# Square roots of four norms on GpSimd, a bias as a matmul, and a new order of the stages

### What is the reference?

```python
x = x + retention(layernorm(x))            # 16 heads of 8, decay mask, then a group norm per feature
x = x + block_sparse_mlp(layernorm(x))     # 4 of 16 blocks of 32 hidden units; + b2 at the end
x = x + latent_attention(layernorm(x))     # causal softmax, 16 heads, rope, output weight W_O
x = x + experts(layernorm(x))              # top 2 of 8 experts, a capacity for each

def layernorm(x, eps=1e-5):
    return (x - mean(x)) / sqrt(var(x) + eps)
# group norm of the retention: (y - mu) * rsqrt(var + eps) * weight + bias, over the whole sequence
```

### Which lines change?

The inverse square roots go from VectorE to GpSimd, as one power with the exponent -0.5. Each layer norm becomes two stages, `var` (statistics, on VectorE, then the power on GpSimd) and `norm` (subtract and multiply, on VectorE); the group norm is split likewise, into `gn_var` and `gn_affine`. Each norm has statistics of its own. The bias b2 is added by a matmul of a row of ones with a row of b2, which opens the accumulation of the MLP's output; GpSimd's addition on the residual goes. The weighted attention sums get a buffer of their own instead of sharing xn3 with the rows to be scattered, so `sums` no longer waits for the scatter of the sequence before; the wait stands at norm 3 now. ScalarE runs one Silu on a single element before the experts. GpSimd's fills of the setup are put behind its stages of pass 0. The list of the stages is written anew for all passes: `project` moves from the end of a pass to the start of the next one, as does `norm2`, and most others change places.

```diff
@@ def stage_order():
-        (f, "lanes"), (t, "clamp", 7), (a, "turn2"), (t, "att", 9), (t, "weigh", 5), (f, "kv", 0), (t, "clamp", 8),
-        (a, "latents"), (t, "weigh", 6), (a, "rope"), (t, "weigh", 7), (f, "kv", 1), (f, "score", 0),
-        (a, "relay_k", 0), (a, "relay_q", 0), (t, "weigh", 8), (f, "score", 1), (a, "relay_k", 1), (a, "relay_q", 1),
-        (t, "clamp", 9), (f, "sum", 0), (f, "score", 2), (f, "sum", 1), (f, "kv", 2), (f, "score", 3),
...
-        (f, "out", 3), (n, "turn0"), (a, "weigh", 4), (f, "mlp_add"), (f, "norm2"), (t, "route"), (n, "project"),
-        (a, "copy_sums", 0)]
+        (t, "copy_sums", 0), (a, "norm2"), (f, "project"), (t, "att", 9), (t, "clamp", 8), (t, "weigh", 5),
+        (t, "clamp", 9), (f, "lanes"), (a, "turn2"), (t, "weigh", 6), (a, "latents"), (t, "weigh", 7), (a, "rope"),
+        (t, "weigh", 8), (f, "score", 0), (t, "weigh", 9), (t, "copy_sums", 1), (f, "kv", 0), (a, "relay_q", 0),
+        (t, "sums", 0), (t, "sums", 1), (a, "relay_k", 0), (f, "kv", 1), (f, "score", 1), (a, "relay_k", 1),
+        (f, "sum", 0), (f, "kv", 2), (t, "output"), (f, "score", 2), (f, "sum", 1), (t, "var3"), (f, "score", 3),
...
+        (f, "mlp_add"), (n, "turn0"), (f, "var2"), (t, "route")]
@@ buffers
-        o_tm = xn3
+        o_tm = sb("o_tm", [TOK, NT, D])
@@ GpSimd
-            def best(b):
-                pool.wait_ge(xn_ready[1], b + 1)
-                G.tensor_tensor(xr[:], xr[:], b2[:].unsqueeze(1).to_broadcast([TOK, NT, D]), ALU.add)\
-                 .then_inc(bias_added, 1)
+            def root(k, x, y):
+                def stage(b):
+                    pool.wait_ge(var_ready[k], b + 1)
+                    G.tensor_tensor(y, x, minus_half[:, 0:y.shape[1]], ALU.pow).then_inc(root_ready[k], 1)
+                return stage
@@ ScalarE, before the experts
+            act.wait_ge(fence_r, 2)
+            S.activation(silu_table[:], silu_table[:], ACT.Silu)
@@ TensorE, mlp_out
                 if k == 0:
                     open_bank(b, "y0")
+                    PE.matmul(bank("y0"), one_row[:], b2[:], start=True, stop=False)
...
-                                  start=(k == 0 and j == 0),
+                                  start=False,
@@ VectorE
-            def rsqrt(link, y, x, a):
-                link(V.tensor_scalar(y.bitcast(i32), x.bitcast(i32), -0.5, float(0x5F3759DF), ALU.mult, ALU.add))
-                for _ in range(3):
-                    link(V.tensor_tensor(a, y, y, ALU.mult))
-                    link(V.scalar_tensor_tensor(out=a, in0=a, scalar=-0.5, in1=x, op0=ALU.mult, op1=ALU.mult))
-                    link(V.scalar_tensor_tensor(out=y, in0=a, scalar=1.5, in1=y, op0=ALU.add, op1=ALU.mult))
+            def variance(k, src):
+                def stage(b):
...
+                    steps.link(ins)
+                    V.tensor_scalar(nv[:, k, :], mv[:, k, :, 1], EPS, None, ALU.add).then_inc(var_ready[k], 1)
+                return stage
+            def norm(k, dst, src):
+                def stage(b):
+                    v.wait_ge(root_ready[k], b + 1)
+                    if k == 3:
+                        v.wait_ge(fence_g, 3 * b + 1)
+                    for j in range(NT):
+                        ins = V.tensor_scalar(dst[:, j, :], src[:, j, :], mv[:, k, j, 0:1], ny[:, k, j:j + 1],
+                                              ALU.subtract, ALU.mult)
+                    ins.then_inc(xn_ready[k], 1)
+                return stage
@@ sums (VectorE)
-                if u == 0:
-                    v.wait_ge(fence_g, 3 * b + 1)
```

More of the change, by code:

```diff
@@ L100, in stage_order @@
     return [
-        (f, "lanes"), (t, "clamp", 7), (a, "turn2"), (t, "att", 9), (t, "weigh", 5), (f, "kv", 0), (t, "clamp", 8),
-        (a, "latents"), (t, "weigh", 6), (a, "rope"), (t, "weigh", 7), (f, "kv", 1), (f, "score", 0),
-        (a, "relay_k", 0), (a, "relay_q", 0), (t, "weigh", 8), (f, "score", 1), (a, "relay_k", 1), (a, "relay_q", 1),
-        (t, "clamp", 9), (f, "sum", 0), (f, "score", 2), (f, "sum", 1), (f, "kv", 2), (f, "score", 3),
-        (t, "weigh", 9), (f, "sum", 2), (t, "sums", 0), (t, "copy_sums", 1), (t, "sums", 1), (a, "relay_q", 2),
@@ L106, in stage_order @@
[L106 to L110, removed]
@@ L111, in stage_order @@
-        (f, "relu", 0), (a, "att", 6), (n, "norm0"), (f, "hidden", 2), (a, "clamp", 4), (f, "relu", 1),
-        (f, "relu", 2), (a, "weigh", 2), (a, "weigh", 3), (a, "att", 7), (a, "clamp", 5), (f, "out", 0),
-        (f, "hidden", 3), (f, "out", 1), (f, "out", 2), (f, "relu", 3), (a, "clamp", 6), (a, "att", 8),
-        (f, "out", 3), (n, "turn0"), (a, "weigh", 4), (f, "mlp_add"), (f, "norm2"), (t, "route"), (n, "project"),
-        (a, "copy_sums", 0)]
+        (t, "copy_sums", 0), (a, "norm2"), (f, "project"), (t, "att", 9), (t, "clamp", 8), (t, "weigh", 5),
@@ new lines, in stage_order @@
+        (t, "clamp", 9), (f, "lanes"), (a, "turn2"), (t, "weigh", 6), (a, "latents"), (t, "weigh", 7), (a, "rope"),
+        (t, "weigh", 8), (f, "score", 0), (t, "weigh", 9), (t, "copy_sums", 1), (f, "kv", 0), (a, "relay_q", 0),
+        (t, "sums", 0), (t, "sums", 1), (a, "relay_k", 0), (f, "kv", 1), (f, "score", 1), (a, "relay_k", 1),
+        (f, "sum", 0), (f, "kv", 2), (t, "output"), (f, "score", 2), (f, "sum", 1), (t, "var3"), (f, "score", 3),
+        (f, "sum", 2), (a, "relay_q", 1), (a, "att", 0), (f, "sum", 3), (a, "values"), (t, "norm3"), (a, "att", 1),
@@ new lines, in stage_order @@
+        (a, "relay_k", 2), (f, "gn_moments"), (a, "clamp", 0), (a, "weigh", 0), (t, "turn3"), (f, "gn_var"),
+        (a, "take"), (a, "relay_k", 3), (f, "gn_affine"), (a, "clamp", 1), (t, "gate"), (f, "gn_apply"),
+        (a, "att", 2), (a, "weigh", 1), (f, "var1"), (a, "relay_q", 2), (a, "att", 3), (f, "norm1"), (a, "clamp", 2),
+        (a, "relay_q", 3), (f, "turn1"), (a, "clamp", 3), (a, "att", 4), (f, "router"), (f, "best"),
+        (f, "hidden", 0), (a, "weigh", 2), (a, "att", 5), (f, "hidden", 1), (a, "clamp", 4), (a, "weigh", 3),
@@ L118 @@
+        (f, "drop"), (f, "relu", 0), (a, "att", 6), (f, "relu", 1), (n, "var0"), (f, "out", 0), (f, "hidden", 2),
+        (a, "att", 7), (f, "relu", 2), (a, "clamp", 5), (a, "clamp", 6), (f, "out", 1), (a, "clamp", 7),
+        (f, "hidden", 3), (f, "relu", 3), (a, "weigh", 4), (a, "att", 8), (n, "norm0"), (f, "out", 2), (f, "out", 3),
+        (f, "mlp_add"), (n, "turn0"), (f, "var2"), (t, "route")]
 ORDER = stage_order()
@@ L180, in uses_before @@
     return b * per_pass + (first + within - (FIRST_LOOP - SHIFT[name]) * per_pass)
-PASS_STEPS = 103
+PASS_STEPS = 48
 def network(nc, io, out):
@@ L231, in network @@
         w1, b1 = sb("w1", [D, HID0]), sb("b1", [D, 4])
-        w2, b2 = sb("w2", [D, 4, D]), sb("b2", [TOK, D])
+        w2, b2 = sb("w2", [D, 4, D]), sb("b2", [1, NT * D])
+        one_row = sb("one_row", [1, TOK])
         w_qk, w_v = sb("w_qk", [D, Q_COLS + D]), sb("w_v", [D, D])
@@ L245, in network @@
         xnT, xnT0 = sb("xnT", [D, T]), sb("xnT0", [D, T])
[L246 to L249, removed]
+        stats, mv = sb("stats", [TOK, 4, NT, 6]), sb("mv", [TOK, 4, NT, 2])
+        nv, ny, minus_half = sb("nv", [TOK, 4, NT]), sb("ny", [TOK, 4, NT]), sb("minus_half", [TOK, NT])
+        silu_table = sb("silu_table", [1, 1])
+        gstats, gvar, groot = sb("gstats", [D, 6]), sb("gvar", [D, 1]), sb("groot", [D, 1])
         gstat, gsum = sb("gstat", [D, 2]), sb("gsum", [D, 2])
@@ L337, in network @@
         xn_ready = [sem(f"norm{k}_ready") for k in range(4)]
+        var_ready, root_ready = ([sem(f"{name}{k}_ready") for k in range(5)] for name in ("var", "root"))
         qT_ready = sem("qT_ready")
@@ L341, in network @@
         state_ready, chunk_done = sem("state_ready"), sem("chunk_done")
-        bias_added = sem("bias_added")
         gstat_ready, gaff_ready, drop_ready = sem("gstat_ready"), sem("gaff_ready"), sem("drop_ready")
@@ L348, in network @@
         route_ready = sem("route_ready")
+        fence_r = sem("fence_r")
         fence_g, scattered = sem("fence_g"), [sem(f"scattered{k}") for k in range(TOPE)]
@@ L416, in network @@
                       (w_router[:], io["w_router"]), (b_router[:], io["b_router"]), (w1[:], io["w1"]), (b1[:], io["b1"]),
-                      (w2[:], io["w2"].rearrange("(m p) d -> p m d", m=4)), (b2[:], io["b2"]), (iota[:], io["c_iota"]),
+                      (w2[:], io["w2"].rearrange("(m p) d -> p m d", m=4)), (b2[:], io["b2"][0:NT, :].rearrange("j d -> (j d)").unsqueeze(0)), (iota[:], io["c_iota"]),
                       (w_qk[:, Q_COLS - ROPE:Q_COLS], io["wkr"][:, 0:ROPE]),
@@ L506, in _ @@
         def _(pool):
+            G.memset(minus_half[:], -0.5).then_inc(fence_r, 1)
+            G.memset(silu_table[:], 0.0).then_inc(fence_r, 1)
+            pool.wait_ge(fence_r, 2)
             G.memset(v_lanes[:], 0.0).then_inc(lanes_zeroed, 1)
@@ L553, in route_rows @@
```

(72 more changed lines are left out.)

### Where does the old version spend its time?

The page is one execution under the profiler, slowest core; times in us unless marked ns, Lnnn a source line. Parts: engine busy times, 40 slices in busy tenths (PEclk is TensorE's granted clock), DMA queues, the critical chain, the costliest instruction groups (busy, mean ns, idle before and its releaser), DMA issues. The chain is left out here.

```text
span 933.2 us, 16772 instructions
## 1 busy us (share of the span) xinstructions
PE 708.9 (76%) x5748; PEld 436.5 (47%) x5748; DVE 546.7 (59%) x1839; ACT 362.8 (39%) x543; POOL 206.3 (22%) x204
## 2 busy tenths in 40 slices
PE   3567698898888877977888797787788338878870
PEld 2344354545464544545455454544443226666750
DVE  3646657775768667776866867675444323323342
ACT  3014465346235515643561464353343003323330
POOL 4000100010401221040122104011202133554562
PEclk9969799959967997999799799978755559989995
DMA  7700000000000000000000000000000123453346
GB/s 228 305 12 1 12 1 2 12 12 2 23 11 11 11 12 22 0 23 11 11 9 14 22 0 24 13 1 10 27 1 10 59 64 91 123 184 102 115 151 197
DMA packets 33927, 45.31 MB, mean 49 GB/s; under 512 B 6826, under 2 KB 22967, under 8 KB 33760
## 3 DMA queue, kind: packets, MB, share of 16 engines
q1 hardware_dynamic: 22096, 27.86, 9.4%
q0 software_dynamic: 4608, 8.42, 2.8%
q10 hardware_dynamic: 7184, 8.53, 2.6%
HBM read 22.62 MB, written 23.29 MB: 49 GB/s over the span
## 5 line engine op out<-in xcount | busy, mean ns | idle before, releaser
L652 ACT ACTIVATE pt<-ps 128x2048 f32<-128x2048 f32 x80 | 150.2, 1878 | 153.2 <-PE ps L882 153.2
L882 PE MATMUL ps<-qkaT 12*128 12x128 f32 (+3 forms) x1024 | 119.6, 581 | 34.8 <-issue 13.5
L529 POOL TENSOR_TENSOR xr<-xr,b 128x512 f32<-128x512 f32 x8 | 31.0, 3881 | 296.9 <-DVE xn L1098 296.9
L568 POOL DMA_INDIRECT y_rows<-pt,to_row x80 | 78.8, 985 | 75.6 <-ACT pt L702 55.8
L908 PE MATMUL ps<-pt,vv 128*32 128x128 f32 (+3 forms) x1024 | 95.1, 495 | 0.2 <-DVE pt L1220 0.2
L1219 DVE SCALAR_TENSOR_TENSOR pt<-pt,causal 128x1024 f32<-128x1024 f32 (+1 forms) x80 | 82.5, 1032 | 18.1 <-ACT pt L652 16.8
L1125 DVE TENSOR_TENSOR probs<-ps,decay 128x2048 f32<-128x2048 f32 x32 | 73.3, 2292 | 29.9 <-PE ps L762 29.9
L882 PEld LDWEIGHTS ps<-qkaT 12*128 12x128 f32 x1024 | 51.2, 240 | 69.6 <-issue 48.5
L1321 DVE TENSOR_TENSOR pt<-pt,ps 128x320 f32<-128x320 f32 x64 | 31.3, 489 | 83.2 <-ACT pt L709 83.2
L547 POOL DMA_INDIRECT queue_x<-xn,put_at x64 | 71.6, 1119 | 21.9 <-issue 21.9
L732 PE MATMUL ps<-ident,xn 128*128 128x128 f32 x160 | 31.0, 328 | 43.2 <-DVE xn L1098 27.5
(11 more groups left out here) (182 smaller groups left out, 1184.3 us busy)
## 6 DMA issues: line engine op xcount, KB each, us to landing
queue_x<-pt ACTq DMA_DIRECT2D x10, 524.0 KB, 8.5
pt<-queue_x SPq DMA_DIRECT2D x16, 327.5 KB, 3.0
y_rows<-pt SPq DMA_DIRECT2D x8, 512.0 KB, 4.9
x_in<-in_x SPq DMA_DIRECT2D x8, 256.0 KB, 2.8
x_mid<-xb SPq DMA_DIRECT2D x8, 256.0 KB, 2.0
pt<-in_w_eg SPq DMA_DIRECT2D x16, 128.0 KB, 2.6
pt<-in_w_eu SPq DMA_DIRECT2D x16, 128.0 KB, 3.1
pt<-in_w_ed SPq DMA_DIRECT2D x16, 128.0 KB, 2.1
```

What stands on the lines that cost most here:

```text
L568: pool.indirect_dma_start(y_rows[n // NE][:, :], bass.IndirectOffsetOnAxis(ap=to_row[:, n, j:j + 1], axis=0), yq[:, n % YBUF, j, :], None, ...
L652: S.activation(pt[:, n % SLOTS_PT, :, :].rearrange("p g c -> p (g c)"), quad, ACT.Exp, scale=QK_SCALE)\
L882: m = PE.matmul(ps[:, 4 + g, col:col + T - t0], kaT[r, k, tile_of(c)], qaT[r, k, t0:T], start=True, stop=True)
```

### How long did it take before?

| what | value |
|---|---|
| time, median of 3 runs | 931.64 us |
| the profiled execution: its time, its span | 935.02 us, 933.2 us |
| TensorE matmuls busy | 708.9 us (76%) |
| VectorE busy | 546.7 us (59%) |
| ScalarE busy | 362.8 us (39%) |
| GpSimd busy | 206.3 us (22%) |
| one pass of the loop: from one row count addition of GpSimd (L541), at 318.78 us, to the next, at 401.05 us | 82.3 us |
| GpSimd's bias addition (L529), 8 of them | 31.0 us, 3881 ns each |
| GpSimd's addition on 128x4 (L541), 8 of them | 1.6 us, 198 ns each |
| GpSimd in a pass, from its row count addition (318.78 us) to the last fence behind the scatter (332.81 us) | 14.0 us |
| the first addition of epsilon on VectorE (L1095), at 5.33 us, while GpSimd fills buffers | 3.87 us (mean of the 32: 286 ns) |

### Faster or slower?

The edit saved 3.0% of the run time.

The kernel after takes 913.8 us (median of 4 runs, 905.3 to 925.77), the kernel before 933.55 us in the same comparison. The ratio is 0.9695, with a 95% interval from 0.9603 to 0.9787: faster by about 3%. A time given here is the median of all runs of a kernel, a ratio compares only the runs within 1.5% of the kernel's fastest, and the runs of the kernel after fall into two groups, 905 us at a mean granted TensorE clock of 0.872 and 922 to 926 us at 0.849 to 0.852: its median stands between them, and the ratio and the profile (905.64 us, span 903.8 us) are of the first. By the two medians alone the gain is 2.1%.

What follows compares the result with a forecast made beforehand. No engine was taken to fill the pass; what bounds it is how late VectorE's and ScalarE's answers reach TensorE. 931.6 - 16 (loop) - 3 (filling) - 2 (drain, table) = about 911 us; predicted 912 us, range 892 to 930.

Steps and rivals of the forecast that it cites:

- the size of the loop's gain: Loop's stages: new order puts other work between waiting pairs, about 2 us a pass net of the added matmul, 14 to 16 us.
- The start: Filling ahead of the loop: begins earlier, as GpSimd's fills beside the first addition of epsilon (3.87 us) come later; 3 us.
- the drain with the table load: End of the kernel: the drain and the table loaded ahead together give 2 us.
- the sum: Whole kernel: 931.6 - 16 - 3 - 2 = about 911 us, for loop, filling, and drain with table load.
- three pairs of producer and consumer: TensorE's waits over seven passes: ScalarE's kT copy 12.1 us, GpSimd's q_dec 10.3 us, VectorE's decay products 7.4 us.
- The relief itself: VectorE: three groups of tiny operations leave, 60.3 us; with first steps and idle time between, about 75 us, 9 us a pass.
- The bias matmul: TensorE: one added 512-column matmul a pass, at most about 0.65 us; GpSimd's bias addition (31.0 us) goes.
- The power: GpSimd: five small powers a pass, one estimated at about 1 us, signals included, with other work put into the gap.
- The rival that roots would stand behind the scatter: GpSimd: roots queue behind the row scatter, 14 us a pass; passes 2 us longer, about 945 us; slower by over 1%: 0.10.

### Why the time came out as predicted, and which steps didn't hold

The forecast was 912 us, within 892 to 930, and the median is 913.8 us. The direction holds, and the size of the loop's gain. The start came out on the wrong side, and the drain with the table load measured 16.8 us in place of 2. That the time stands within 2 us of the forecast is luck: the median lies between runs of 905 us and runs of 922 to 926 us. In the profiled executions (935.02 and 905.64 us) the spans differ by 29.4 us, where the sum had 21. In what follows "the start" is the time up to GpSimd's first row count addition, "the five passes" are those from there to the sixth such addition, "the fifth pass" is the last of them, in which the hardware loop has ended, and "the drain" is the two passes behind it.

**The main cause** is two things. In the passes, the new order and the relief of VectorE from the Newton steps gain only together: the five passes went from 413.0 to 399.9 us. With all the parts but the old order, the kernel took 931.98 us (ratio 0.9956, interval to 1.0004); with the new order and the roots on VectorE, bias and shared buffer as before, 987.41 us (ratio 1.0592); with both, 913.8 us (ratio 0.9695). The 987.41 us contain four stops of VectorE, 12.2 us in all, which neither kernel has; but the start and the fifth pass, where nothing stops, were also 11.1 and 8.6 us longer than in the kernel before. The second thing is the drain, 15.2 us shorter, most of it by the attention sums' own buffer: with that buffer alone undone the two drain passes took 99.6 us in place of 87.9 us, 11.7 us more. The start was 5.9 us shorter in that run, for a reason that stays open, so that its profiled execution was longer by 7.3 us; its ratio rose from 0.9695 to 0.9866.

**The loop: right in size, and wrong in part of its reason.** The step said that VectorE's busy time matters less than when its answers reach TensorE, that the new order puts other work between three pairs of producer and consumer, and that this is worth 2 us a pass, 14 to 16 us in all. Measured were 2.6 us a pass, 13.1 us over five passes, and nothing over the passes ahead of them (+0.5 us). But of the three waits one vanished (q_dec, 10.3 us over seven passes), one halved (decay products, 7.4 to 3.8 us) and one stayed (the kT copy, 12.1 to 12.5 us), and as others came in front of the same matmuls, TensorE's idle time there went only from 31.6 to 29.9 us. The largest fall was at a wait that the step didn't name: in front of the attention scores of the third sublayer, from 24.5 to 13.6 us over those seven passes, most of it the wait for ScalarE's exponentials (11.3 to 2.6 us). That is the order's work: with all the other parts and the old order this wait measured 11.6 us. What the step missed too is how far the order leans on the relief: with the Newton steps back on VectorE in the new order, 8.2 us of VectorE time a pass, the kernel took 994 us, and 988 us with VectorE's code moved by 100 instructions. In the latter a pass took 92.2 us, where the shorter kind of pass of the kernel after takes 78.2: 4.7 us more of TensorE idle, in it a wait of 3.2 us behind a stop of VectorE at the loop's turn, and 9.2 us more in TensorE's own matmuls, whose mean granted clock fell from 0.93 to 0.83.

The relief itself was put at about 75 us, 9 us a pass. The three rows of Newton steps with their first steps are 67.0 us busy in the trace of before, with 13.9 us idle in front of them, which makes 80.9 us; measured were 63.7 us less of VectorE busy over the span (546.7 to 483.0 us), 8.6 us a pass. VectorE also waited 13.6 us over seven passes for GpSimd's powers, a term that the sum lacks.

**The clock was left out of the sum.** At a clock of 0.93 a pass of the kernel after takes 78.2 us, 4.0 us less than one of before at 0.92 (82.3 us). At 0.88 it takes 82.3 us, with TensorE idle for only 8.9 us. Of the five passes of the kernel after two are of the second kind; of those of before one is low, 84.8 us at 0.86. So 2.6 us a pass are left of 4.0. What decides between the two kinds of pass was not found.

**The start: wrong.** The step gave 3 us, because GpSimd's fills now come behind the first root; measured were 0.5 us more. The addition of epsilon did fall from 3.87 to 0.17 us, but the fills then met the next operation: two of VectorE's first four subtractions, side by side, took 6.5 and 6.3 us in place of 0.34, and the first transposes started at 13.8 instead of 12.5 us. In the kernel after, VectorE and then GpSimd's last large fill:

```profile
5.22 0.17 DVE L1100 TENSOR_SCALAR nv<-mv 128x4 f32<-128x4 f32 x1
6.55 7.07 DVE L1110 TENSOR_SCALAR xn<-x_in,mv,ny 128x128 f32<-128x128 f32 x4 [1.16 <-POOL ny L519]
```

```profile
11.17 1.79 POOL L553 MEMSET ka_tm<- 128x2048 f32 x1
```

The Trainium skill, page "SBUF — State Buffer", section "SBUF: two separate sides", says that GpSimd and a VectorE instruction that works through both pairs of SBUF ports can't share the second pair: whoever starts first has it for its whole instruction, and the other is blocked. The trace agrees in that the two subtractions ended only at about 13.1 us, when the last large fill had (12.96 us); they stood through a row of fills, and not through one instruction of GpSimd. And the projection, moved to the next pass, got behind ScalarE's issuing of ten fills of the queue: its first copy comes at 29.1 instead of 17.4 us. With the projection moved back, the kernel took 899.84 us (ratio 0.9649, interval 0.9573 to 0.9724), which is not apart from 0.9695, so that the late projection costs anything in the end isn't shown. In that trace the first copy comes at 17.6 us, but of the lead of 11.5 us only 2.4 us are left at the end of the start.

**The drain: under-sized.** The step gave 2 us to the drain and the table load together; the drain measured 15.2 us, and the part behind it, in which the table load stood, 1.6 us. The wait was in the trace of before. In the last pass TensorE was idle for 6.95 us, until VectorE had written the attention sums, and VectorE for 8.32 us, until GpSimd had scattered the rows that share their buffer:

```profile
731.95 1.09 PE L732 MATMUL ps<-ident,xn 128*128 128x128 f32 x4 [6.95 <-DVE xn L1228]
```

```profile
730.26 0.36 DVE L1227 RECIPROCAL den_r<-ps 128x32 f32<-128x32 f32 x1 [8.32 <-POOL pool_one L553]
```

In the passes of the loop the same wait is hidden, and the average over the span hides the drain. The misses of the start and the drain have opposite signs, but they don't balance: with the loop they leave the sum, 21 us, 8.4 us short of the 29.4 us between the profiled executions.

**The bias matmul: mis-sized.** One float32 matmul of 512 columns was put at 0.65 us, the mean of one row of the profile; it stands there as two of about 0.6 us that overlap, 1.1 us of TensorE a sequence (8.5 us for eight). The power was sized well: 1.02 us for 128x4 values, and about 1.2 us from VectorE's variance to the subtraction. The rival that roots would stand behind the scatter did not come true: GpSimd was idle, waiting for the variance, before every power.

### What carries over to other kernels?

When an order of stages has been fitted to the durations of a kernel, neither the order nor the durations can be judged alone: here the parts without the order changed the time by -0.4%, not apart from nothing, the order without the parts by +5.9%, and both together by -3.1%. Price the fill and the drain as stretches of their own, since a wait that the loop hides (a buffer shared with a slow scatter) is paid in full there: TensorE waited 7.2 us with the shared buffer and 1.0 us without. And when work is moved away from a slow neighbour in time, look at what stands next to it then: the fills only changed the victim, from 3.87 us on one instruction to 6.5 us on another.

### What did the runs show of the hardware?

- Passes with more waits of TensorE had a lower granted clock. With the Newton steps back on VectorE in the new order, the clock stood at 0.50, the lower of its two levels (1.2 GHz), for 3 us and more behind waits of 2.43 and 5.7 us, and a pass with 4.7 us more of idle time took 13.9 us longer. But low stretches also came without a long wait: in the kernel after the clock was 0.50 from 436.7 to 452.7 us, with no wait of over 0.9 us in the 20 us before, in a pass of 82.3 us, and the pass before it, of 78.2 us, has no such stretch. The rows show these side by side; no run changed the clock alone. The middle of that stretch, and the same place of the pass before it:

```profile
440.70:444.70 4.00, 4.00 (x28) 2.57 (x25) 2.85 (x6) 1.54 (x3) 0.08 (x1) 0.50 0.00 0
```

```profile
360.70:364.70 4.00, 3.20 (x34) 1.58 (x27) 2.79 (x15) 3.14 (x3) 1.02 (x1) 1.00 0.23 66
```

- With the Newton steps on VectorE and the new order, VectorE stopped for 5.3 to 5.6 us at each of the four turns back of the hardware loop, and for about 3 us when the same code stood 100 instructions later. The kernel before, with as many Newton steps, has no such stop, and the kernel after, without them, none. The profile's queue q14, which carries instructions, moved 36 and 37 packets in the runs with stops, 14 and 16 in the two kernels compared:

```profile
q14 instruction: 36, 0.29, 0.1%
```

```profile
q14 instruction: 14, 0.11, 0.0%
```

  The Trainium skill, page "Runtime: NRT & Kernel Launch", section "Instruction fetch mechanics", says that a taken branch whose target lies outside the two blocks held has to fetch by DMA before going on. The greater number of packets agrees with that, though no row ties a packet to a stop; it stays open why the kernel before has none and why the move shortened the stops and did not end them.
- GpSimd's power costs 1017 ns on 128x4 float32 values and 553 ns on 128x1, where its addition on 128x4 takes 198 ns.
